# First context attention: scores of two 64-row tiles into two banks, outputs per head in 32 columns

### What does this kernel compute?

```python
d = Cx // H                                        # 256 // 8
qh = (x @ wq.T + bq).reshape(Bx, N, H, d).transpose(0, 2, 1, 3)
kh = (memory @ wk.T + bk).reshape(Bx, -1, H, d).transpose(0, 2, 1, 3)
vh = (memory @ wv.T + bv).reshape(Bx, -1, H, d).transpose(0, 2, 1, 3)
a = jax.nn.softmax(jnp.einsum('bhnd,bhmd->bhnm', qh, kh) / jnp.sqrt(jnp.float32(d)), axis=-1)
ca = jnp.einsum('bhnm,bhmd->bhnd', a, vh).transpose(0, 2, 1, 3).reshape(Bx, N, Cx)
```

### Which lines change?

The two score tiles of a batch are no longer the two chunks of features but the two 64-row halves of the partitions: a matmul takes 64 rows (two heads) of the queries and keys of one chunk, and the two halves, which use different rows of the array, are issued one after the other into their two banks. Both tiles are issued ahead of the transposes of the batch before, and VectorE takes both maxima first. The block-diagonal queries shrink from four heads per chunk to two. The outputs are made per head: 16 matmuls per batch with 32 columns of values and 64 moving columns of probabilities, in place of 8 with 64 and 128, so each head lands in its own 32 partitions. VectorE adds the bias and moves both chunks in one operation without a mask. On VectorE the reciprocals also change place: the second one now comes before the second part of the search, not after it.

```diff
     def attention():
         for i in range(NB + 1):
+            if i < NB:
+                out.extend([("aS", i, s) for s in range(2)])
             for s in range(2):
-                if i < NB:
-                    out.append(("aS", i, s))
                 if i > 0:
                     out.append(("aPT", i - 1, s))
...
-    QD = KQV[:, 2048:4096].rearrange("p (b c h n) -> p b c h n", b=2, c=2, h=8)
+    QD = KQV[:, 2048:2560].rearrange("p (b c h n) -> p b c h n", b=2, c=2, h=2)
...
                 for c in range(2):
                     for kc in range(2):
-                        for jj in range(2):
-                            j = 2 * c + jj
-                            s, pr = j // 2, j % 2
-                            ins = pe.matmul(ps[jj * 64:(jj + 1) * 64, c * P:(c + 1) * P],
-                                            VB[:, b % 2, kc, j * 64:(j + 1) * 64],
-                                            PT[:, (2 * b + s) % 4, pr * 256 + kc * P:pr * 256 + (kc + 1) * P],
+                        for g in range(4):
+                            hd = 4 * c + g
+                            at = c * 256 + kc * P + g % 2 * SQ
+                            ins = pe.matmul(ps[32 * g:32 * g + 32, c * SQ:(c + 1) * SQ],
+                                            VB[:, b % 2, kc, 32 * hd:32 * hd + 32],
+                                            PT[:, (2 * b + g // 2) % 4, at:at + SQ],
                                             start=(kc == 0), stop=(kc == 1))
...
+                if i < NB:
+                    for s in range(2):
+                        claim(pe, ("aS", i, s))
+                    for c in range(2):
+                        for s in range(2):
+                            at = slice(64 * s, 64 * s + 64)
+                            ins = pe.matmul(bank(("aS", i, s))[:, c * SK:(c + 1) * SK], QD[at, i % 2, c, :, :],
+                                            KT[at, i % 2, c, :], start=True, stop=True)
+                            if c:
+                                ins.then_inc(filled(("aS", i, s)), 1)
                 for s in range(2):
-                    if i < NB:
-                        ps = claim(pe, ("aS", i, s))
-                        for pr in range(2):
-                            ins = pe.matmul(ps[:, pr * 256:(pr + 1) * 256], QD[:, i % 2, s, 2 * pr:2 * pr + 2, :],
-                                            KT[:, i % 2, s, :], start=True, stop=True)
-                        ins.then_inc(filled(("aS", i, s)), 1)
                     if i > 0:
                         pe.wait_ge(S("a_scaled"), 2 * (i - 1) + s + 1)
                         turned_probs(("aPT", i - 1, s), PR[:, (2 * (i - 1) + s) % 4, :])
...
+        def attended_first(b):
+            ps = finished(dve, ("aO", b))[:, 0:2 * SQ].rearrange("p (c n) -> p c n", c=2)
+            bias = cols[:, COL_AT["cv_b"]:COL_AT["cv_b"] + 2]
+            dve.tensor_tensor(FT[:, :, b * SQ:(b + 1) * SQ], ps, each(bias, SQ), ALU.add)\
+               .then_inc(taken(("aO", b)), 1)
...
             for i in range(NB + 1):
-                for s in range(2):
-                    if i < NB:
+                if i < NB:
+                    if i >= 2:
+                        written(dve, ("aS", i - 2, 1))
+                    for s in range(2):
                         ps = finished(dve, ("aS", i, s)).rearrange("p (c n) -> p c n", c=2)
-                        if i >= 2:
-                            written(dve, ("aS", i - 2, 1))
                         dve.tensor_reduce(nmx[:, i % 2, 2 * s:2 * s + 2], ps, AX.X, ALU.max, negate=True)\
                            .then_inc(S("a_max"), 1)
-                    if (i, s) == (6, 0):
-                        add_attention()
-                    if i < NB and s > 0:
-                        invert(i, s - 1)
-                    if i > 0:
-                        transposed(i - 1, s)
-                    if i < NB:
-                        search()
+                if i == 6:
+                    add_attention()
+                if i > 0:
+                    transposed(i - 1, 0)
+                if i < NB:
+                    search()
+                    invert(i, 0)
+                if i > 0:
+                    transposed(i - 1, 1)
                 if i < NB:
                     invert(i, 1)
+                    search()
                 if i < NB and long_batch(i):
                     search()
                 if i > 0:
-                    attended("a", i - 1, 12, "cv_b")
+                    attended_first(i - 1)
...
                 for c in range(2):
-                    ins = pool.tensor_tensor(QD[:, b % 2, c, 0:4, :], over(FV[:, c, tok], 4),
-                                             each(hmask[:, 0:4], SQ), ALU.mult)
+                    ins = pool.tensor_tensor(QD[:, b % 2, c], over(FV[:, c, tok], 2), each(hmask[:, 12:14], SQ),
+                                             ALU.mult)
```

More of the change, by code:

```diff
@@ L2123, in block_diagonal @@
                 if b >= 2:
-                    finished(pool, ("aS", b - 2, 1))
+                    for s in range(2):
+                        finished(pool, ("aS", b - 2, s))
                 if b % 4 == 0:
```

### Where does the old version spend its time?

How to read it: one execution, slowest core, us unless ns; L and a number is a source line. 1 busy time by engine, 2 the same in 40 slices (tenths; PEclk the granted TensorE clock), 3 DMA queues, 4 the chain that set the end, 5 groups by cost and what they waited for, 6 DMA issues and landing times.

```text
span 576.2 us, 12478 instructions
## 1 busy us (share of the span) xinstructions
PE 524.1 (91%) x4922; PEld 446.8 (78%) x4922; DVE 421.8 (73%) x1182; ACT 289.5 (50%) x588; POOL 115.0 (20%) x130
## 2 busy tenths in 40 slices
PE   5889999889799996899989999997899988999997
PEld 4668888678686665788868777776789978999897
DVE  3796888875877476564789489998788787874562
ACT  3246566532424576475523286774235334974650
POOL 0225643340001010000000179996000000000000
PEclk9969999878989898786999999999799999999999
DMA  8950000000020000300000450000020002232001
GB/s 279 418 210 3 1 2 3 2 2 1 1 75 0 2 1 2 75 21 1 2 2 1 193 246 1 2 1 2 1 74 2 2 2 74 74 130 90 0 2 38
DMA packets 8394, 29.35 MB, mean 51 GB/s; under 512 B 1808, under 2 KB 3472, under 8 KB 6032
## 3 DMA queue, kind: packets, MB, share of 16 engines
q1 hardware_dynamic: 8336, 28.55, 13.7%
HBM read 28.02 MB, written 0.52 MB: 50 GB/s over the span
## 4 chain that ended last, share of the span: by engine, by line
PE 74%; DVE 18%; ACT 5%; issue 3%; DMA 0%; DVEq 0%; SPq 0%; ACTq 0%
PE psum L562 22%; PE psum L543 16%; PE psum L604 7%; PE psum L590 5%; DVE RC L1568 4%; PE psum L574 4%; PE psum L553 3%; PE psum L624 3%; PE psum L698 3%; PE psum L651 2%; PE psum L637 2%; PE psum L773 2%; ACT RC L1108 1%; PE psum L712 1%; PE psum L534 1%
## 5 line engine op out<-in xcount | busy, mean ns | idle before, releaser
L1108 ACT ACTIVATE RC<-BIG,nbias 128x2048 bf16<-128x2048 uint16 x31 | 62.0, 2000 | 31.6 <-DVE nbias L1516 28.0
L1568 DVE TENSOR_SCALAR RC<-BIG,cand 128x2048 bf16<-128x2048 uint16 x93 | 67.1, 777 | 0.0
L574 PEld LDWEIGHTS psum<-onesb,RC 128*128 128x128 bf16 x1488 | 43.3, 97 | 15.7 <-issue 8.5
L574 PE MATMUL psum<-onesb,RC 128*128 128x1 bf16 x1488 | 45.2, 164 | 7.5 <-DVE RC L1568 6.0
L2168 POOL TENSOR_SCALAR PR<-PR,rinv 128x256 f32<-128x256 f32 x48 | 46.6, 984 | 11.8 <-DVE rinv L1716 11.6
L2140 POOL TENSOR_SCALAR PR<-PR,rinv 128x256 f32<-128x256 f32 x32 | 32.5, 1028 | 50.5 <-DVE rinv L1664 50.5
L1128 ACT ACTIVATE PR<-PR,nmx 128x256 f32<-128x256 f32 x64 | 32.0, 500 | 19.4 <-DVE nmx L1707 19.3
L543 PE MATMUL psum<-FT,RC 128*128 128x256 f32 x128 | 31.6, 401 | 3.6 <-DVE RC L1615 2.2
L543 PE MATMUL psum<-FT,RA 128*128 128x256 f32 x112 | 30.8, 432 | 2.8 <-ACT FT L1097 2.8
L543 PE MATMUL psum<-CTX,RA 128*128 128x256 f32 x128 | 32.7, 401 | 0.0
L604 PE MATMUL psum<-RC,BIG 128*128 128x256 f32 x128 | 32.3, 406 | 0.0
(11 more groups left out here) (277 smaller groups left out, 1303.0 us busy)
## 6 DMA issues: line engine op xcount, KB each, us to landing
RA<-in_fw SPq DMA_DIRECT2D x8, 1024.0 KB, 4.9
RC<-in_ffn_w SPq DMA_DIRECT2D x2, 1024.0 KB, 11.7
RA<-in_lin_w SPq DMA_DIRECT2D x2, 1024.0 KB, 18.5
CTX<-in_ctx SPq DMA_DIRECT2D x1, 1792.0 KB, 16.3
rows<-in_rows SPq DMA_DIRECT2D x1, 1674.0 KB, 7.0
RB<-in_mask SPq DMA_DIRECT2D x2, 512.0 KB, 7.2
RC<-in_eq_w SPq DMA_DIRECT2D x1, 1024.0 KB, 4.7
RC<-in_ek_w SPq DMA_DIRECT2D x1, 1024.0 KB, 6.9
```

The costliest lines, as they stand in the source:

```text
L574: ins = pe.matmul(ps[:, q:q + 1], smask[:, q, i * P:(i + 1) * P], onesb[:], start=(i == 0), stop=(i == 15))
L1108: act.activation(smask[:, 0, :], KEY[:, 0, :], ACT.Sign, bias=nbias[:], accum_out=signs[:])\
L1568: dve.tensor_scalar(smask[:, q, :], key(q, phase), cand[:, q:q + 1], None, ALU.is_lt)\
```

### What were the times without the change?

| | before |
|---|---|
| median of 3 runs | 572.85 us (571.91 to 576.86) |
| the profiled execution, own time | 578.02 us |
| the profiled execution, span | 576.2 us |
| PE, PEld busy | 524.1 us (91%), 446.8 us (78%) |
| DVE, ACT, POOL busy | 421.8 us (73%), 289.5 us (50%), 115.0 us (20%) |
| chain that ended last, by engine | PE 74%, DVE 18%, ACT 5%, issue 3% |
| scores of this attention, L651 on the chain | 2.2% |
| outputs of this attention, L637 on the chain | 2.2% |

### Faster or slower?

New time over old: 0.9894, so faster.

The changed kernel takes 565.37 us in the median (563.88 to 572.09), the kernel before 572.41 us beside it (571.91 to 576.86): a ratio of 0.9894, with a 95% interval of 0.9847 to 0.9942. The profiled execution of the changed kernel has a span of 562.0 us where that of before has 576.2 us; the first took 563.88 us at a mean granted clock of 0.961, the second 578.02 us at 0.943, so the two spans lie further apart than the medians.

What follows compares the result with a forecast made beforehand. TensorE alone was taken to bound the short batches, and a chain through VectorE's additions and the search the long ones. Gains of 3.6, 1.0 and 4.0 us summed to 8.6 us, giving 564.3 us, range 559.5 to 569.5.

Steps and rivals of the forecast that it cites:

- Its sum: Whole kernel: 3.6 us from batches 1 to 3, 1.0 from batch 0, 4.0 from batches 4 to 7; 8.6 us, all kept.
- Short batches: Batches 1 to 3: up to 1.4 us of TensorE each until VectorE binds, so 1.2 us each, 3.6 us.
- The sizes of the three operations: Per batch: scores 1.0 us less, outputs 1.02 to 0.55 us, additions 0.96 to about 0.35 us.
- The reading of the later attention: Scores: four such matmuls on separate array rows, two banks at a time, take 1.06 us there, so 1.0 us less per batch.
- VectorE begin to bind: Batches 1 to 3: VectorE, at about 6.5 us of work plus waits for ScalarE, limits the gain to 1.2 us each.
- Batch 0: First batch of the attention: 1.0 us less.
- Between the keys of two long batches: Batches 4 to 7: additions and outputs come off the chain, 1.0 us less each, 4.0 us in all.
- The term that failed: Batches 4 to 7: both maxima ahead of the count lose most of the scores' gain; 1.0 us each remains from additions and outputs.
- The forecast's rival: TensorE idles more, clock halves for two more batches, 8.80 us of work each: about 580 us; chance of slower 0.04.

### Why was the prediction right?

The forecast was 564.3 us with a range of 559.5 to 569.5, against 565.37 us measured. It gave most of its weight to over 1% faster; the measured 1.1% lies there, with an interval (0.6 to 1.5%) that reaches below. Its sum was 8.6 us; the medians differ by 7.0 us, and the attention stage in the two traces by 9.4 us, counted from the matmuls for batch 1's keys to the second linear layer behind the attention (96.92 us before, 87.51 after). Short batches are those with two parts of the bit search, 0 to 3, long ones those with four, 4 to 7. **The main cause is work taken off the path that ends last in the attention: on TensorE in the short batches, 8.79 to 7.83 us each, and in the long ones the outputs and VectorE's additions, which stand between two steps of the bit search.** With the outputs per head and the single addition alone, the stage fell to 91.7 us; with the half-row scores alone it was 98.3 us and the kernel 1.1% slower, with some 5.9 us of that stage, by estimate, lost in pieces at the lower clock. The difference by stretches; in the last one the work is the same and only the clock differs:

| stretch | predicted us less | measured us less |
|---|---|---|
| first transposes of the kernel to batch 1's keys (batch 0, ahead of the stage) | 1.0 | 0.15 |
| batch 1's keys to batch 4's (batches 1 to 3) | 3 x 1.2 = 3.6 | 0.25 + 0.96 + 0.96 = 2.17 |
| batch 4's keys to the end of the last outputs (batches 4 to 7) | 4 x 1.0 = 4.0 | 0.96 + 0.49 + 0.55 + 1.30 + 1.11 = 4.41 |
| last outputs to the second linear layer (clock) | not in the sum | 2.83 |

- **The sizes of the three operations were right.** Scores were forecast at 1.06 us and measured at 1.06, outputs at 0.55 and 0.58, the addition at 0.35 and 0.29. The outputs are 1.6% of the chain before, 9.2 us, not the 2.2% of the table. The reading of the later attention, that matmuls on separate rows run at the same time, was right too, though its matmuls have 32 rows and these have 64: with the halves kept apart by other work, two half-row matmuls took 1.06 us alone, as long as four take together, and in the changed kernel their records start in pairs 6 to 7 ns apart. The Trainium skill says in "TensorEngine Tiling (Array Packing)", section "Theoretical Speedup", that a dimension of at most 64 allows up to 2x; here 2.03 to 1.06 us is 1.9x, and only with both halves next to each other.
- **Short batches: mechanism right, size off.** 1.2 us was forecast, 0.96 came. Scores and outputs took 1.41 us off TensorE, and 0.45 us came back: 0.21 in the transposes (0.88 to 1.09 us for both) and 0.24 in the search's total (the sum of the counts over the partitions, 0.12 to 0.36 us), which now has to wait for VectorE's copy of the count: the copy ends at 63.93 us, the total's weight load starts at 64.05. With the second maximum behind that copy the total took 0.21 us and a short batch 7.67. The forecast had VectorE begin to bind by its amount of work, 6.5 us; it was busy for 6.91 of 7.83 us and did not, and TensorE stayed on the chain throughout. VectorE binds by its order alone, in that one wait. The two parts of the change add up: outputs alone gave 0.44 us, scores alone 0.52. The stretch from batch 1's keys to batch 2's holds no outputs yet, and gave 0.25 us. The Trainium skill, same page, section "Key Properties", says that a change of tiling mode drains TensorE; the trace fits, with transposes of 128 rows at 0.59 us behind half-row scores and 0.44 behind full-row ones. Their first weight load starts 0.30 us after the start of the last half-row matmul, and 0.00 us after that of the last full-row one, also with the halves kept apart, where the profile names no other engine that it waits for.
- **Batch 0 was oversized.** Its scores stand ahead of the point where TensorE sets the pace: the chain there runs through the comparisons of the search and both maxima (1.29 us).
- **Between the keys of two long batches, half of the forecast.** 0.49 and 0.55 us came for 1.0 (the 0.96 ahead of them is a stretch that still runs like a short batch). The term that failed is the second maximum: the forecast let it eat the scores' gain only, and it ate most of the additions' too. From the end of the outputs to the end of the next total the path fell only from 5.98 to 5.77 us, and from 7.56 to 7.44 in the batch behind. VectorE saved 0.96 - 0.29 = 0.67 us and then spent about 0.6 us more ahead of the count. With the second maximum moved behind VectorE's copy of the count, and all else as in the changed kernel, the path was 5.37 us for 5.77, and 7.04 for 7.44, even with a total that was 0.2 us longer at the lower clock.
- **The last two batches gave 1.30 and 1.11 us for 1.0.** One set of outputs there runs at the lower clock before and after, and saves 1.93 - 1.01 = 0.92 us, twice as much as at the full clock.
- **The clock turned the other way in the traces.** The forecast's rival was that TensorE, idling more, would be granted the lower level for two more batches, and the time be about 580 us (564.3 and twice 8.80 make 581.9). At the end of the stage it was granted it for one stretch less: the kernel before waits 1.86 us for the last copy of probabilities, and then does two sets of first-layer matmuls in 3.62 and 2.70 us; the changed kernel has no such wait and needs 1.83 us for each. That is 2.83 us outside the sum, and a second trace of the kernel before showed the same stretch. By chance it makes up, in the traces, for the terms being too large together, 8.6 us against 0.15 + 2.17 + 4.41 = 6.7 us.
- **The rival is real in variants.** With the half-row scores but the old outputs, the kernel was 1.1% slower than before, and with half-row scores and new outputs in the old order of work 1.2% slower (0.6 and 0.4% against the median of all runs of before); both traces show keys of the attention at the lower clock that the kernel before does at the full one. At the same mean granted clock of 0.949, a run of each took 573.27 and 570.99 us, and one of the kernel before 575.07 us; as far as single runs tell, they lose by the clock and not by the work.

Open is how much of the 7.0 us between the medians is the clock. The stage of the whole change was 87.5 us in one trace; the same kernel with only the order of its four score matmuls altered, which changed no duration of theirs by more than 0.01 us, took 90.6 us for it (39.08 to 129.64), with two sets of keys at the lower clock. Runs with the same mean granted clock bound it: at 0.961 two runs of the changed kernel took 563.88 and 564.27 us and six of the kernel before 567.8 to 569.6; at 0.955 one took 566.47 us and five of before 572.2 to 573.0. That is 3.5 to 6.5 us less, though the same mean needn't mean the same stretches at the lower level, and these runs were not timed side by side. The changed place of the reciprocals was not tried by itself.

That the shorter wait is what kept the clock up at the end of the stage is argued from the order of events, and no run here changes it by itself. TensorE waits 1.86 and 1.75 us there in the two traces of the kernel before, and the clock falls; with the outputs alone, and with the score halves kept apart, it waits 1.22 and 1.20 us, and the clock stays at 1.00. So a wait at this place isn't enough for the fall. Nor is it shown that runs of the kernel before at its highest mean clock, 0.961, have this fall at all.

### What carries over to other kernels?

Price a smaller tile from a like tile elsewhere in the trace, and take the price only where the tiles that are to overlap stand together in the queue: apart, the half-row matmuls gained nothing. When two results become ready together, don't let the engine behind handle both at once if something on the chain waits for a small operation after the first; here about 0.6 us of each of the two long batches that could be compared went that way. Moving the second result back gave no clear gain in the kernel's time, 563.81 us for 565.37. Where a kernel goes from one granted clock to the other, compare the stage batch by batch at the same clock before crediting a gain to the change.

### What did the runs show of the hardware that was not expected?

TensorE was granted the lower of its two levels (1.2 of 2.4 GHz) after a stretch without any idle time in the trace. In the kernel with the score halves kept apart, busy time of the engines by stretches of 2 us, TensorE busy throughout (the figure behind POOL's is the granted clock, which is 0.50 in the next 2 us):

```profile
62.00:64.00 2.00, 2.00 (x53) 1.90 (x51) 1.20 (x4) 2.00 (x6) 1.03 (x3) 1.00 0.03 8
64.00:66.00 2.00, 2.00 (x10) 1.60 (x9) 1.53 (x4) 0.91 (x5) 0.72 (x1) 0.65 0.00 0
```

The other way, the kernel with the outputs alone kept 1.00 behind a stretch in which TensorE was busy for 0.78 of 2.00 us:

```profile
124.00:126.00 2.00, 0.78 (x34) 0.52 (x32) 1.34 (x4) 1.13 (x4) 0.00 (x0) 1.00 0.00 0
126.00:128.00 2.00, 2.00 (x59) 1.90 (x53) 0.51 (x3) 0.00 (x0) 0.00 (x0) 1.00 0.04 8
```

So idle time just before is neither needed for a fall of the clock here nor enough for one; what sets it stays open. Runs of one kernel differ with it too: beside the experiments, the kernel before took 567.8 to 569.6 us where the clock of the run averaged 0.961, and 577.2 to 578.7 us where it averaged 0.943, 11 us between the ends. The Trainium skill says in "TensorE: Matmul & The Clock Gate", section "Part 1: The HAM clock gate (the "warmup" mystery)", that the number of matmuls at the lower clock varies from run to run of the same kernel. The page says it of a kernel's start; the spread here agrees in kind, but the falls of the clock told of here lie in the middle of the program.

The order of the four half-row matmuls in the queue played no part: both chunks of one half and then both of the other took 1.07 us, alternating 1.06 us. In both orders the records start in pairs, one of each half, so a matmul of the second half ran ahead of one of the first that stands before it in the kernel; whether TensorE or the translation of the program put it there is not shown.

VectorE operations on 8 elements and on 1 element per partition took 1.80 and 1.90 us while GpSimd copied 2 x 2,048 16-bit elements per partition (3.72 us), in the kernel with the outputs alone; away from that copy they take 0.17 and 0.15 us.
